# First layer: half of each x load issued from ScalarE's queue instead of SP's

### Which function is being tuned?

```python
def _L0_conv_ref(x, weight, bias):          # 3x3 convolution, 32 -> 32 channels, int8 values
    x_q = _quantize(x, S_X)
    w_q = _quantize(weight, S_W)
    acc = lax.conv_general_dilated(x_q, w_q, window_strides=(1, 1), padding=((1, 1), (1, 1)), ...)
    out_fp = acc * (S_X * S_W) + bias[None, :, None, None]
    out_q = jnp.clip(jnp.round(out_fp / S_OUT), QMIN, QMAX)
    return out_q * S_OUT

# --- layer 0 ---
x = x + _L0_conv_ref(_gn(x), ...)           # _gn: normalisation over pairs of channels of an image
# --- layer 1 ---
x = x + _L1_conv_ref(_gn(x), ...)           # 1x1 convolution, filters from its pooled output, 5x5 depthwise
```

### What was edited?

SP issues the loads of x for the lower 64 partitions (r = 0, 1) as before. ScalarE's queue issues those for the upper 64 (r = 2, 3), in the opening pass too. In the loop SP's turn n loads chunk n + 5, and ScalarE's turn n loads chunk n + 3, ahead of its rounding; each waits for the store of the chunk that held the slot. The streamed halves stay with SP.

```diff
-        def load_chunk(sp, xv, b, n):
+        def load_chunk(eng, xv, b, n, rows):
             s = n % X_SLOTS
-            for r in range(Q):
-                sp.dma_start(xt[C * r:C * r + C, s, :, :], xv[b, n, r, :, :, :]).then_inc(x_loaded[s], 16)
-
+            for r in rows:
+                eng.dma_start(xt[C * r:C * r + C, s, :, :], xv[b, n, r, :, :, :]).then_inc(x_loaded[s], 16)
+
+        def load_first(eng, rows):
+
+            for i, n in enumerate([*range(AHEAD, N), *range(AHEAD)]):
+                if i >= X_SLOTS:
+                    eng.wait_ge(first_read, i - X_SLOTS + 1 + START)
+                load_chunk(eng, xv, 0, n, rows)
+
+        def load_ahead(eng, b, m, more, rows):
+
+            if AHEAD <= m < N:
+
+                eng.wait_ge(x1_stored[m % X_SLOTS], (b * (2 * LOAD) + (LOAD if m >= X_SLOTS else 0)) + 16)
+                load_chunk(eng, xv, b, m, rows)
+            elif more and N <= m < N + AHEAD:
+                eng.wait_ge(x1_stored[m % X_SLOTS], b * (2 * LOAD) + 2 * LOAD + 16)
+                load_chunk(eng, next_x, b, m - N, rows)
...
-            for i, n in enumerate([*range(AHEAD, N), *range(AHEAD)]):
-                if i >= X_SLOTS:
-                    sp.wait_ge(first_read, i - X_SLOTS + 1 + START)
-                load_chunk(sp, xv, 0, n)
+            load_first(sp, (0, 1))
 
             def body(b, more):
                 for n in range(N + 1):
-                    m = n + X_SLOTS - 3
...
+                    load_ahead(sp, b, n + X_SLOTS - 3, more, (0, 1))
...
@@ -392,6 +398,7 @@
 
             def body(b, more):
                 for n in range(N + 2):
+                    load_ahead(act, b, n + X_SLOTS - 5, more, (2, 3))
                     if n < N:
                         round_x(b, n)
...
+                load_ahead(act, b, N + AHEAD - 1, more, (2, 3))
                 if more:
                     gs.scalar(act, b + 1)
 
+            load_first(act, (2, 3))
+            act.wait_ge(first_read, N - AHEAD + START)
             gs.scalar(act, 0)
```

### What did one profiled run look like?

One profiled execution on the slowest core, in us unless ns is written; L12 is line 12 of the kernel. 1 busy time (PEld: TensorE's weight loads), 2 busy tenths in 40 slices (PEclk: granted clock), 3 DMA queues, 4 the chain that ended last, 5 costly groups with the idle time before them and its releaser, 6 DMA issues.

```text
span 7566.2 us, 113303 instructions
## 1 busy us (share of the span) xinstructions
PE 5144.7 (68%) x43798; PEld 3402.5 (45%) x43798; DVE 5236.3 (69%) x5651; ACT 3292.3 (44%) x1645; POOL 995.8 (13%) x1700
## 2 busy tenths in 40 slices
PE   0766666666666753776777776777777677777677
PEld 0111111111111213665666665666666566666566
DVE  4676767777676873666777776766666677677676
ACT  0655546455554743333443343443333343444343
POOL 0011101011010111111111111111111111111111
PEclk9888878877888876888888888888888888888888
DMA  9999999999999866777778778778877877877877
GB/s 199 263 257 285 262 284 261 270 281 272 281 263 290 255 182 137 184 181 193 182 184 198 177 190 197 185 181 204 188 181 187 197 188 177 202 182 179 193 185 184
DMA packets 1136887, 1615.31 MB, mean 213 GB/s; under 512 B 84538, under 2 KB 642874, under 8 KB 1132346
## 3 DMA queue, kind: packets, MB, share of 16 engines
q1 hardware_dynamic: 689154, 928.05, 52.8%
q0 software_dynamic: 166336, 537.04, 24.1%
q10 hardware_dynamic: 280832, 142.62, 8.3%
HBM read 1068.53 MB, written 538.84 MB: 212 GB/s over the span
## 4 chain that ended last, share of the span: by engine, by line
DMA 21%; DVE 14%; PE 9%; issue 8%; SPq 7%; ACT 3%; another core or an unknown queue 1%; POOL 0%; ACTq 0%; DVEq 0%; POOLq 0%
DMA c_x<-x_scratch 12%; DMA c_xr<-x_scratch 9%; PE c_tps L1052 8%; DVE c_z L971 7%; SPq L844 5%; DVE c_xr L1007 5%; DVE c_feat L997 2%; ACT c_z L942 2%; SPq L832 1%; ACT c_feat L959 1%; PE c_cps L1032 0%; PE c_cps L1034 0%; PE c_cps L1033 0%; SPq L849 0%
## 5 line engine op out<-in xcount | busy, mean ns | idle before, releaser
L1052 PE MATMUL c_tps<-c_feat,c_tt 123*128 123x256 f16 (+1 forms) x20736 | 2660.2, 292 | 1183.8 <-DVE c_xr L1007 923.9
L1052 PEld LDWEIGHTS c_tps<-c_feat,c_tt 123*128 123x128 f16 (+1 forms) x20736 | 2130.7, 104 | 1603.3 <-DVE c_xr L1007 878.3
L1007 DVE SCALAR_TENSOR_TENSOR c_xr<-c_tps,c_xr 57x1024 f32<-57x1024 f32 (+1 forms) x1152 | 1403.7, 1218 | 1225.7 <-DMA c_xr<-x_scratch 1114.9
L942 ACT ACTIVATE c_z<-c_x,c_rs 128x1952 f16<-128x1952 f32 x288 | 1062.4, 3690 | 1418.9 <-DMA c_x<-x_scratch 1320.3
L428 PE MATMUL b_ps<-b_xq,w0main 128*128 128x512 bf16 x3072 | 954.1, 416 | 808.5 <-ACT b_q L390 671.5
L959 ACT ACTIVATE c_feat<-c_cps 122x1024 f16<-122x1024 f32 x576 | 818.6, 1423 | 1492.5 <-PE c_cps L1034 1239.0
L911 POOL DMA_DIRECT2D out_dram<-c_xr x1152 | 666.8, 580 | 4040.1 <-DVE c_xr L1007 3962.9
L971 DVE SCALAR_TENSOR_TENSOR c_z<-c_x,c_rs,c_z 128x1952 f16<-128x1952 f32 x288 | 1030.8, 3579 | 195.0 <-ACT c_z L942 192.0
L390 ACT ACTIVATE b_q<-b_ps,q_bias 128x1024 int8<-128x1024 f32 x512 | 549.9, 1113 | 1031.9 <-DVE b_x L506 965.1
L1032 PE MATMUL c_cps<-w_high,c_z 128*128 128x128 f16 x4608 | 813.9, 221 | 190.6 <-DVE c_z L971 122.3
L441 PE MATMUL b_ps<-b_xq,w0edge 64*32 64x512 bf16 x3048 | 926.9, 415 | 0.0
(11 more groups left out here) (130 smaller groups left out, 2283.4 us busy)
## 6 DMA issues: line engine op xcount, KB each, us to landing
b_x<-in_x_dram SPq DMA_DIRECT2D x552, 512.0 KB, 15.3
x_scratch<-b_x POOLq DMA_DIRECT2D x512, 512.0 KB, 10.8
c_xr<-x_scratch SPq DMA_DIRECT2D x576, 384.0 KB
out_dram<-c_xr POOLq DMA_DIRECT2D x576, 384.0 KB, 5.1
b_stream<-in_x_dram SPq DMA_DIRECT2D x672, 256.0 KB, 12.9
c_x<-x_scratch SPq DMA_DIRECT2D x112, 976.0 KB, 17.4
c_x<-x_scratch ACTq DMA_DIRECT2D x112, 976.0 KB, 20.9
c_tt<-table_scratch SPq DMA_DIRECT2D x64, 576.0 KB
```

The source lines that it names most:

```text
L942: act.activation(split_part(0, part), positions(part), ACT.Identity, scale=rs[:, :]).then_inc(zh_done, 1)
L1007: last = dve.scalar_tensor_tensor(res, tps[PR * h:PR * h + n, s % 2, :, :], 1.0 / FS, res, ALU.mult, ALU.add)
L1052: last = pe.matmul(tps[:, s % 2, o % 4, :], tt[0:rows, o, tp, 2 * d:2 * d + 2, :].rearrange("k w m -> k (w m)"), feat[0:rows, (e * N + i) ...
```

### How long did it take before?

| What | Value |
|---|---|
| Time, median of 3 runs (lowest to highest) | 7573.34 us (7562.2 to 7585.82) |
| Time of the profiled execution | 7568.03 us |
| Its span | 7566.2 us |
| VectorE busy | 5236.3 us (69%) |
| TensorE matmul busy | 5144.7 us (68%) |
| ScalarE busy | 3292.3 us (44%) |
| DMA | 1615.31 MB, mean 213 GB/s |

### What was expected?

The prediction took full DMA engines to bound the first layer, about 2,700 of 7,566 us. A quarter of the opening's 31 us plus 10 us of stream waits made 18 us; with a slower way at 7,657, it predicted 7,555, range 7,465 to 7,625.

### Did it help?

New time over old: 0.9731, so faster.

The changed kernel takes 7367.63 us (median of 4 runs, 7351.44 to 7387.16) beside 7571.06 us before (now also 4 runs, 7562.2 to 7585.82): 203.4 us less, a ratio of 0.9731 with a 95% interval of 0.9702 to 0.9759. The forecast was 7,555 us with a range down to 7,465.

A forecast was written before the change was run, and what follows sets the result against it.

The forecast's parts named there:

- the 16 DMA engines look full: First layer: opening read at 219 GB/s, share 1.07; loop loads and stores at 260 to 278 GB/s, share 0.97 to 1.03.
- the stream waits would only change place: Loop: if the engines are full, VectorE's waits for the stream tile's DMA only move; some 2,500 us stays.
- sized as 31 us at best: Opening, about 153 us for 33.6 MB at 219 GB/s; 122 at the loop's 275, up to 31 us; a quarter taken.
- 10 us from shorter queueing: Loop: of about 80 us stream waits an image, perhaps 1 or 2 come back, 7 to 14 us; 10 taken.
- two chunks later in program order: Loop's upper x loads: later in program order, but ScalarE runs ahead of VectorE, so they still land before use.
- the forecast's way to a slower time: ScalarE, held by late stores, issues upper loads late; VectorE waits 84 us over seven images, giving 7,657 us; slower 0.24.
- ScalarE's added work: Loop: ScalarE's new wait, for a chunk's store five back, mostly falls into its 9.4 us waits for VectorE's sums.

### Why was the prediction wrong?

The forecast was 7,555 us, 18 us less; the kernel became 203.4 us faster.

**The step that failed: "the 16 DMA engines look full".** The forecast read a DMA share of about 1 as a limit of the whole DMA system and concluded that, as no byte is removed, the stream waits would only change place and the loop would stay. The share is no such limit. In the opening the same engines, at a share of 1.05 to 1.07, moved 219 GB/s with one queue of loads into 32 partitions each, 360 with two such queues on different halves of the partitions, and 387 with one queue whose loads covered all 128. In the loop they moved 260 to 278 GB/s before at a share of 0.97 to 1.03, and 287 to 294 after at 0.97 to 0.99.

**The main cause.** A second queue of loads reached rate that the share of the engines hid, in each stage in another way. *In the opening*, 58 us of the gain, loads into one half of the partitions share about 220 GB/s; the change puts loads of the lower and the upper half beside each other, and so both halves' rate is nearly had at once, 360 GB/s. It is not the number of queues: two queues that run over the same quarters of the partitions in step moved 242 GB/s, and one queue with loads of all 128 partitions 387. Nor is it the source: with the rows that the two queues read together exchanged and the destinations kept, the rate stayed at 358. The Trainium skill, page "SBUF — State Buffer", section "Door 1: The DMA port swizzle", states that partitions 0 to 31 reach half of the memory's DMA ports, as 0 to 63 do, with an asymptote of about 218 GB/s; the trace agrees, with 219 for loads of 32 partitions. *In the loop*, 136 us of the gain, the loads got a larger part beside the stores: 184 GB/s beside a store instead of 139 (600 to 2200 us, slices of 1 us), the store 181 instead of 207, while loads without a store stayed at 227 instead of 223.

**The opening** was sized as 31 us at best, from the rate of the loop, and only a quarter of it was counted. It gave 58.4 us (first scales at 187.4 us before, 129.0 after). The loop's 275 GB/s were no bound for it: they are in the main a mean of stretches in which narrow loads alone moved 223 GB/s and of others in which loads and stores together moved 346.

**The loop** was to keep its time, with 10 us from shorter queueing. It gave 136 us, 19.4 us an image, all of it in VectorE's wait for streamed halves, which fell from 80.4 to 59.4 us an image. The halves of the partitions count for little there: with two queues that each served both halves an image took 320.8 us and loads moved 179 GB/s beside a store, against 318.4 us and 184 as changed. With one queue and all loads over 128 partitions an image took 285.5 us, by another way: such loads moved 337 GB/s without a store and 154 beside one. What stays open is why loads from two queues move more beside a store, and how much of the shorter wait comes from that rate and how much from SP's queue holding 1 MB of x ahead of a streamed half instead of 2. The loads put into another order on SP's queue alone took 344.2 us an image instead of 337.8, but there 2 MB of x still lay between the streamed halves of two turns, so that does not decide it.

**What held.** The upper loads, two chunks later in program order, left at most some 9 us after the lower ones from the second image to the seventh, but for the first chunk loaded for an image, with 14 to 15 us, and VectorE did not wait for the resident chunks: the forecast's way to a slower time did not occur. ScalarE's added work (its idle time ahead of the rounding of x grew by some 57 us in 1,600 us) did not reach the end, because ScalarE waits for VectorE anyway, 542.7 us in the same stretch.

The Trainium skill, page "SBUF — State Buffer", section "Can I just issue two DMAs to hit both halves?", answers no and gives 6% for two loads on the two halves. Here it is 360 against 219 GB/s, 64% more, with loads of 512 KB that landed 21 us after their issue and were issued every 3 us on each queue, so some seven of them under way on each. The measurement decides; a forecast by that rule would have failed in the same way as this one.

### What carries over to other kernels?

Before calling a stage DMA-bound, divide the bytes by the time and ask which partitions the transfers under way cover: a share near 1 was seen here at 219 and at 387 GB/s. Where a tile is loaded in partition slices, let a load cover all 128 partitions if the layout allows it (the loop took 285.5 us an image with such loads instead of 337.8). Where that is not possible, a second queue of loads can help in two ways: with loads of both halves under way at a time (360 GB/s instead of 219 in the opening), and beside stores (184 GB/s of loads instead of 139 in the loop, 318.4 us an image). Read the loads' rate apart for stretches with and without a store. Widen first the loads that an engine waits for: widening only the others gave 1.2 us an image, as these mostly ran beside stores, where all loads together moved 148 GB/s.

### What did the hardware show that was not expected?

One queue is not slow as such: SP's carried 387 GB/s in the opening. Two queues in step on the same 32 partitions got 201 to 220 GB/s together, no more than one. The median landing time told of the backlog here, not of the rate: a 512 KB load of x in the opening landed in 20.5 us at 219 GB/s and in 21.3 us at 360, as more of them were under way (26 were issued in 60 us before, 39 after). And beside a store, loads and stores together moved between 345 and 368 GB/s in the loop of every kernel here (346 before, 365 after, 362 with all loads wide); what the second queue changed is mostly how much of it went to the loads.
